# Both choices' rows loaded side by side and added by VectorE; the routed stage's first rows made inside attention's last group

**Trace summary.** One profiled execution on the slowest core, in us unless ns is written; L12 is line 12 of the kernel. 1 busy time (PEld: TensorE's weight loads), 2 busy tenths in 40 slices (PEclk: granted clock), 3 DMA queues, 4 the chain that ended last, 5 costly groups with the idle time before them and its releaser, 6 DMA issues.

```text
span 1718.6 us, 37365 instructions
## 1 busy us (share of the span) xinstructions
PE 1623.1 (94%) x12589; PEld 1550.6 (90%) x12590; DVE 1204.6 (70%) x2492; ACT 999.6 (58%) x1735; POOL 522.8 (30%) x597
## 2 busy tenths in 40 slices
PE   8999999999999989778777999999999999999998
PEld 7799999999999978777667999999999999999888
DVE  6677787777778866566545766766666667666587
ACT  5566666666655555344434566666666666666653
POOL 2553444223100013335543122222222222222231
PEclk9999999999999999798878999999999999999999
DMA  3234333111013252111213213113313322111596
GB/s 123 81 111 144 134 111 111 44 50 38 26 38 136 105 166 100 57 51 69 72 59 113 87 59 105 62 58 109 103 62 107 106 87 80 58 61 48 130 291 183
DMA packets 69610, 160.36 MB, mean 93 GB/s; under 512 B 12932, under 2 KB 17924, under 8 KB 68872
## 3 DMA queue, kind: packets, MB, share of 16 engines
q1 hardware_dynamic: 44872, 93.96, 15.8%
q0 software_dynamic: 23248, 62.97, 12.2%
q10 hardware_dynamic: 1392, 2.10, 0.3%
HBM read 90.75 MB, written 68.24 MB: 93 GB/s over the span
## 4 chain that ended last, share of the span: by engine, by line
PE 50%; DVE 4%; issue 4%; DMA 2%; another core or an unknown queue 2%; ACT 2%; DVEq 0%; ACTq 0%; SPq 0%; POOLq 0%
PE f_bank L917 30%; PE f_bank L31 5%; PE f_bank L33 5%; PE f_bank L32 5%; PE f_bank L899 2%; DMA w_all<-y_rows 1%; PE f_bank L890 1%; DMA y_rows<-more_rows,goes_to 1%; DVE f_prod L976 1%; DVE f_aT_lo L968 0%; ACT spare_rows L1380 0%; PE f_bank L1510 0%; PE f_bank L1508 0%; PE f_bank L1525 0%
## 5 line engine op out<-in xcount | busy, mean ns | idle before, releaser
L917 PE MATMUL f_bank<-f_xT_lo,w_cur_hi 128*128 128x256 f32 x1136 | 321.2, 283 | 0.0
L917 PE MATMUL f_bank<-f_xT_hi,w_cur_lo 128*128 128x256 f32 x1136 | 320.8, 282 | 0.0
L917 PE MATMUL f_bank<-f_xT_hi,w_cur_hi 128*128 128x256 f32 x1136 | 318.9, 281 | 0.4 <-ACT f_silu_g L954 0.4
L1346 POOL DMA_INDIRECT y_rows<-more_rows,goes_to x142 | 139.1, 980 | 434.5 <-ACT more_rows L1452 248.5
L976 DVE TENSOR_TENSOR f_prod<-f_silu_g,f_bank 128x512 f32<-128x512 f32 x206 | 141.6, 688 | 166.3 <-PE f_bank L917 104.6
L917 PE MATMUL f_bank<-f_xT_hi,w_shared 128*128 128x256 f32 x1024 | 215.7, 298 | 6.2 <-DVE f_xT_lo L1667 4.2
L1840 DVE TENSOR_TENSOR w_cur_lo<-w_all,w_cur_hi 128x1024 fp32r<-128x1024 f32 x142 | 173.5, 1222 | 62.3 <-ACT w_cur_hi L1414 61.4
L917 PEld LDWEIGHTS f_bank<-f_xT_hi,w_cur_hi 128*128 128x128 f32 x1136 | 215.7, 190 | 0.6 <-issue 0.6
L917 PEld LDWEIGHTS f_bank<-f_xT_hi,w_cur_lo 128*128 128x128 f32 x1136 | 213.3, 188 | 0.0
L917 PEld LDWEIGHTS f_bank<-f_xT_lo,w_cur_hi 128*128 128x128 f32 x1136 | 212.9, 187 | 0.0
L950 ACT ACTIVATE f_aT_hi<-f_prod 128x512 fp32r<-128x512 f32 x165 | 103.5, 627 | 163.3 <-DVE f_prod L976 146.6
(11 more groups left out here) (282 smaller groups left out, 4431.6 us busy)
## 6 DMA issues: line engine op xcount, KB each, us to landing
more_rows<-x_rows POOLq DMA_DIRECT2D x71, 260.0 KB, 2.9
XS<-in_x SPq DMA_DIRECT2D x32, 256.0 KB, 3.1
XR<-in_x SPq DMA_DIRECT2D x32, 256.0 KB, 2.8
x<-XR SPq DMA_DIRECT2D x32, 256.0 KB, 2.1
Z<-x SPq DMA_DIRECT2D x4, 2048.0 KB, 11.2
w_all<-y_rows SPq DMA_DIRECT2D x32, 256.0 KB, 5.9
w_all<-y_rows POOLq DMA_DIRECT2D x32, 256.0 KB, 6.5
out<-Z SPq DMA_DIRECT2D x31, 256.0 KB, 4.6
```

Source lines behind the costliest of these rows:

```text
L917: mm = pe.matmul(out[:, 2 * P * i:2 * P * i + 2 * P], w, x, start=(c == 0 and n == 0), stop=(c == HC - 1 and n == 2))
L1346: pool.indirect_dma_start(d.y_rows, bass.IndirectOffsetOnAxis(ap=goes_to[:, par, t:t + 1], axis=0), y[:, t, :], None).then_inc(y_sent[t], 16)
```

**Old kernel.**

| | us |
|---|---|
| median of 3 runs (lowest to highest) | 1717.81 (1712.23 to 1719.11) |
| profiled execution, its own time | 1720.16 |
| its span | 1718.6 |
| TensorE busy | 1623.1 (94%) |
| VectorE busy | 1204.6 (70%) |
| ScalarE busy | 999.6 (58%) |
| VectorE busy from 1619.0 to 1718.6 | 77.73 of 99.60 |
| TensorE busy in the same stretch | 85.57 |

**Computes.**

```python
# x: (4, 2048, 256) f32; c: (4, 256); 8 experts, 2 chosen; I = 512; one head of 128
mod = silu(c) @ wmod                       # sa, ca, ga, sb, cb, gb, 256 wide each
ga, gb = sign(ga) * max(|ga|, 0.25), sign(gb) * max(|gb|, 0.25)   # sign(0) = +1
h = layernorm(x) * (1 + ca) + sa
x = x + ga * attention(h)                  # q, k, v: 256 -> 128; softmax over 2048 keys; w_o
h = layernorm(x) * (1 + cb) + sb
shared = (silu(h @ gate.T) * (h @ up.T)) @ down.T
probs = sigmoid(h @ router_w.T + routing_bias)
scores, indices = top_k(probs, 2); scores /= sum(scores)
routed = sum over the two chosen experts e of
         scores_e * ((silu(h @ gate_w[e]) * (h @ up_w[e])) @ down_w[e])
out = x + gb * (shared + routed)
```

**Modification.** Rows 0 and 1 of the routed stage (two tiles each) are normalised by ScalarE, scaled and shifted by VectorE and turned by TensorE in attention's last group, into places that hold nothing of attention at that time; ScalarE also normalises rows 2 there. To that end several buffers get other addresses. The fillers of TensorE (`keep_busy`) are changed from 4 + 10 + 4 to 7. Rows 2 are turned inside the first gate and up product, behind the router's part. The last two groups' statistics move behind attention's block. At the end SyncE loads both choices' rows, each into its own half of `w_all`, and VectorE adds them; GpSimd's accumulating DMA is gone. The cut diff:

```diff
+                if G == ALL - 1:
+                    act.wait_ge(wo_split, 3 * NB)
+                    act.wait_ge(piece_out, 32 * PIECES)
+                    act.wait_ge(d.offset_done, 1)
+                    for b in d.first_half:
+                        act.wait_ge(d.x_loaded[b], 16)
...
                     rows_high(m + 1)
+                if G == ALL - 1:
+                    for m in range(2):
+                        normalise_rows(act, d, m)
                 high(G, 1, 1, 0, 2)
+            next_rows = s_pair[1][:, 512:1024]
+            normalise_rows(act, d, 2)
+            both_high(act, d, next_rows, 0, 0)
             output_high(ALL - 1)
+            both_high(act, d, next_rows, 1, 1)
...
+            next_rows = s_pair[1][:, 512:1024]
+            pe.wait_ge(exp_done, 4 * ALL)
             values(ALL - 1, 0)
+            turn_rows_of(pe, d, next_rows, 0)
             values(ALL - 1, 1)
+            pe.wait_ge(d.xT_lo_done, 1)
+            turn_rows_of(pe, d, next_rows, 1)
             project(ALL - 1)
-            keep_busy(pe, d, s_pair[0], 4)
+            keep_busy(pe, d, s_pair[0], 7)
...
+                if G == NG * (NB - 1) + 4:
+                    offsets(dve, d, 0, NB - 2)
...
+                if G == ALL - 1:
+                    dve.wait_ge(rows_moved, 32)
                 low(G, 1, 0, 0, 1)
                 low(G, 1, 0, 1, 1)
                 if G + 1 < ALL:
                     first_max(G + 1, 0)
-                if G >= 1:
+                if 1 <= G < ALL - 1:
                     residual(G - 1)
                 if G + 1 < ALL:
                     second_max(G + 1, 0)
+            scale_rows(dve, d, 0)
+            shift_rows(dve, d, 0)
             low(ALL - 1, 1, 1, 0, 2)
+            residual(ALL - 2)
+            scale_rows(dve, d, 1)
+            shift_rows(dve, d, 1)
+            both_low(dve, d, s_pair[1][:, 512:1024], 0, 0)
             denominators(ALL - 1)
-            residual_statistics(ALL - 2)
-            offsets(dve, d, 0, NB - 2)
             output_low(ALL - 1)
+            both_low(dve, d, s_pair[1][:, 512:1024], 1, 1)
             residual(ALL - 1)
-            residual_statistics(ALL - 1)
+
+            def last_statistics():
+                residual_statistics(ALL - 2)
+                residual_statistics(ALL - 1)
+
+            d.last_statistics = last_statistics
...
+def normalise_rows(act, d, m):
+
+    for part in range(2):
+        n = m + d.steps * part
+        act.activation(rows_at(d, m)[:, part, :], d.Z[:, d.home(n), :], ACT.Identity, scale=d.rstd[:, n:n + 1],
+                       bias=d.offset[:, n:n + 1]).then_inc(d.norm_done, 1)
+
+
+def scale_rows(dve, d, m):
+
+    dve.wait_ge(d.norm_done, 2 * m + 2)
+    dve.tensor_tensor(rows_at(d, m), rows_at(d, m), both_halves(d, m, 2), ALU.mult).then_inc(d.scaled_done, 1)
+
+
+def shift_rows(dve, d, m):
+
+    dve.wait_ge(d.scaled_done, m + 1)
+    dve.tensor_tensor(rows_at(d, m), rows_at(d, m), both_halves(d, m, 1), ALU.add).then_inc(d.rows_ready, 1)
+
+
+def turn_rows_of(pe, d, bank, m):
+
+    HC = (d.row - 4) // P
+    pe.wait_ge(d.rows_ready, m + 1)
+    for c in range(2 * HC):
+        mm = pe.transpose(bank[:, P * c:P * c + P], rows_at(d, m)[:, c // HC, P * (c % HC):P * (c % HC) + P], d.ident[:])
+    mm.then_inc(d.xT_mm, 1)
+
+
+def turned_both(bank):
+
+    return bank[:, 0:4 * P].rearrange("p (s c t) -> p s c t", s=2, c=2)
+
+
+def both_high(act, d, bank, m, k):
+
+    act.wait_ge(d.xT_mm, m + 1)
+    act.activation(both_rows(d.xT_hi, k), turned_both(bank), ACT.Copy).then_inc(d.xT_hi_done, 1)
+
+
+def both_low(dve, d, bank, m, k):
+
+    dve.wait_ge(d.xT_hi_done, m + 1)
+    dve.tensor_tensor(both_rows(d.xT_lo, k), turned_both(bank), both_rows(d.xT_hi, k).bitcast(F32),
+                      ALU.subtract).then_inc(d.xT_lo_done, 1)
...
+    BESIDE = range(8)
...
-        slots = d.w_all[:, 0, 0:SLOTS * C * H].bitcast(F32).rearrange("p (r t h) -> p r t h", r=SLOTS, t=C)
+        in_slots = lambda e: d.w_all[:, e, 0:SLOTS * C * H].bitcast(F32).rearrange("p (r t h) -> p r t h", r=SLOTS, t=C)
+        slots, second = in_slots(0), in_slots(1)
...
                 sp.dma_start(slots[:, k % SLOTS], y_v[0, :, n:n + C, :]).then_inc(y_in[k % SLOTS], 16)
+                if k % SLOTS in BESIDE:
+                    sp.dma_start(second[:, k % SLOTS], y_v[1, :, n:n + C, :]).then_inc(y_sum[k % SLOTS], 16)
...
             for k in range(CHUNKS):
+                if k % SLOTS in BESIDE:
+                    continue
                 n = C * chunk_order[k]
                 pool.wait_ge(y_in[k % SLOTS], 16 * (k // SLOTS + 1))
                 pool.dma_start(slots[:, k % SLOTS], y_v[1, :, n:n + C, :], accum_op=ALU.add
...
-            normalise(0)
-            normalise(1)
-            f.act_both_high(act, 0, 0)
-            normalise(2)
-            f.act_both_high(act, 1, 1)
...
-            keep_busy(pe, d, r_bank, 10)
-            turn(0)
-            keep_busy(pe, d, r_bank, 4)
-            turn(1)
             pe.wait_ge(router_split, 2)
             pe.wait_ge(d.shared_ready, 16)
             for n in range(ALL):
-                if n + 2 < ALL:
+                if 0 < n < ALL - 2:
                     turn(n + 2)
...
-                f.pe_pair_gate_up(pe, n, n, shared_weights, f.prod_done, n - 1, router(n) if routed else iter(()))
+                f.pe_pair_gate_up(pe, n, n, shared_weights, f.prod_done, n - 1,
+                                  chain(router(n), [lambda: turn(2)] if n == 0 else []) if routed else iter(()))
...
+            added = [0]
+
+            def add_second(k):
+                if k % SLOTS in BESIDE:
+                    dve.wait_ge(y_in[k % SLOTS], 16 * (k // SLOTS + 1))
+                    dve.wait_ge(y_sum[k % SLOTS], 16 * (k // SLOTS + 1))
+                    dve.tensor_tensor(slots[:, k % SLOTS], slots[:, k % SLOTS], second[:, k % SLOTS],
+                                      ALU.add).then_inc(second_added, 1)
+                    added[0] += 1
+                    dve.wait_ge(second_added, added[0])
+
             def gate_chunk(k):
+                if not ALL + FIRST <= C * chunk_order[k] < NT - C:
+                    add_second(k)
                 dve.wait_ge(y_sum[k % SLOTS], 16 * (k // SLOTS + 1))
                 c = chunk_order[k]
...
+                if (ALL + i) % C == 0:
+                    add_second(k)
...
-            scale(0)
-            shift(0)
-            scale(1)
-            shift(1)
-            f.dve_both_low(dve, 0, 0)
             scale(2)
             shift(2)
-            f.dve_both_low(dve, 1, 1)
+            d.last_statistics()
+            dve.wait_ge(d.stats1_done, NT)
             join_statistics(dve, d, NB - 1)
```

More of the change, by code:

```diff
@@ L7 @@
 from contextlib import ExitStack
+from itertools import chain
 import numpy as np
@@ L80, in attention_phase @@
         assert o + 2 * HC * GQ + 1024 + W <= 6 * W
-        XR = sb("XR", [P, 3, 2, H], F32)
+        prob = sb("prob", [P, 2, S], F32)
+        flat = prob[:, :, :].rearrange("p a s -> p (a s)")
+        assert nc.sbuf_base == d.h0_at
         wo_masked = sb("wo_masked", [P, H], F32)
         wo_gated = sb("wo_gated", [P, H], F32)
+        sign = sb("sign", [NB, H], F32)
+        piece_raw = sb("piece_raw", [P, W], F32)
+        cT = sb("cT", [P, HC, NB], F32)
+        ce = sb("ce", [P, HC, NB], F32)
+        mod_cols = sb("mod_cols", [P, 2, HC, NB], F32)
+        assert nc.sbuf_base >= d.h0_at + 4 * (d.steps // len(d.groups) + 3) * d.row
         wo_hi = sb("wo_hi", [P, 2, H], F32R)
+        assert nc.sbuf_base >= d.h0_at + 8 * (d.steps // len(d.groups)) * d.row
+        XR = sb("XR", [P, 3, 2, H], F32)
         wo_lo = sb("wo_lo", [P, 2, H], F32R)
@@ L87, in attention_phase @@
         mask_f = sb("mask_f", [P, 1], F32)
[L88 to L91, removed]
         stats = sb("stats", [P, 3, 2, 6], F32)
@@ L95, in attention_phase @@
         rstd = sb("rstd", [P, 3, 2], F32)
[L96 to L100, removed]
         wmod_rows = region("wmod_rows", [P, 2, HC, 512], F32, d.z_at + 4 * S * 5)
@@ L105, in attention_phase @@
         row_buf = XR[0:NB, :, :, :].rearrange("p a t h -> p (a t h)")[:, 0:4 * H].rearrange("p (k n) -> p k n", k=2)
[L107 to L110, removed]
         oT_hi = sb("oT_hi", [P, GQ], F32R)
@@ L117, in attention_phase @@
         rden = sb("rden", [P, 2, 2], F32)
-        piece_raw = sb("piece_raw", [P, W], F32)
+        pT_hi = sb("pT_hi", [P, RING, GQ], F32R)
+        pT_lo = sb("pT_lo", [P, RING, GQ], F32R)
+        early_hi = pT_hi[:, 0:NT, :].rearrange("p (m c) q -> p m c q", c=HC)
+        early_lo = pT_lo[:, 0:NT, :].rearrange("p (m c) q -> p m c q", c=HC)
+        assert nc.sbuf_base <= d.xT_at
+        qT_hi = sb("qT_hi", [P, QS, GQ], F32R)
+        qT_lo = sb("qT_lo", [P, QS, GQ], F32R)
+        assert nc.sbuf_base >= d.xT_at + 48 * H
         PIECES = len(d.matrices)
@@ L854, in gated_blocks @@
     f.y_bank = f.bank[4:6]
```

(65 more changed lines are left out.)

**Outcome.** Run time stayed within half a per cent, up by 0.5%.

The changed kernel takes 1724.92 us (median of 10 runs, 1720.49 to 1727.61), the kernel before 1716.32 us in the same comparison (10 runs, 1712.23 to 1719.11). The ratio is 1.005, 95% interval 1.0038 to 1.0062: 8.6 us slower.

A forecast was written before the change was run, and what follows sets the result against it. The prediction took TensorE to set the pace in late tiles before the change and VectorE after it. It summed 1717.8 - 7 (seam) + 11 (end) to about 1722 us, range 1711 to 1729.

The forecast's parts named there:

- 11 us for the end: At the end: 25.3 us of additions less 14.3 us of VectorE idle time leaves 11 us added.
- VectorE becomes what sets the pace at the end: Late pairs of tiles: three chunks to most pairs add 2.4 us, so VectorE and no longer TensorE sets the pace.
- The additions are worth 32 x 0.79 = 25.3 us of VectorE's time: At the end: 32 additions of 128x512 on VectorE, dependent pairs starting 0.79 us apart, add 25.3 us.
- 14.3 us of VectorE's idle time take them up: From 1619 us on: VectorE is idle 15.7 us, of which the last 1.4 can't be filled; 14.3 offsets the additions.
- TensorE keeps its clock: No clock term for the end; TensorE's full clock was named only at the seam, in the faster case, giving 9 us.
- The waits on the accumulating DMA are a gain: At the end: VectorE's 3.5 + 2.4 us of waits for w_all<-y_rows go, with TensorE standing behind it.
- The seam saves 7 us: From attention to the routed stage: the first gate product comes near 622 instead of 629.01, saving about 7 us.
- no other stage changes: Outside seam and end: the profile's sum sees no other stage changed, so no term was added.
- The sum: Whole kernel: 1717.8 - 7 + 11 = about 1722 us, from seam and end.

The follow-up runs named there:

- the seam's part alone: The changed kernel with the accumulating DMA put back for all eight slots, against the kernel before: 1713.75 us against 1716.46 us, ratio 0.998.

**Why the prediction was right, and where it was off.**

The changed kernel took 1724.92 us; 1722 us had been forecast, in a range of 1711 to 1729. The main cause of the slower time is the 32 additions that VectorE now makes at the end. With everything in place but the additions cut from 512 to 8 elements a partition, the kernel took 1713.5 us, 11.4 us less. With the accumulating DMA put back and no additions it took 1713.75 us. The end changed alone in the kernel before cost 11.9 us (1728.33 against 1716.46).

That the forecast came so near is in part luck: two terms of its sum were wrong in opposite directions, its 11 us for the end against 11.9 measured rests on an account of idle time that did not hold, and the 7 us of the seam were 2.7 in the whole.

- **VectorE becomes what sets the pace at the end.** Right for the last pairs of tiles. Such a pair takes 10.12 us from f_prod to f_prod where it took 9.15, and VectorE no longer waits there. Three additions 0.72 us apart are 2.16 us, less the 1.14 us that VectorE stood idle in a pair: 1.0 us. The Trainium skill, page "VectorE: DVE Perf Modes", section on the TRN2 errata, gives (N + 151) / 0.96 ns for such an fp32 addition, 691 ns for N = 512; the trace agrees, with 0.69 us. In the two pairs ahead of them it does not hold: with four additions each (4 x 0.72 = 2.9 us) they grow from 10.5 to 13.5 us, so that nothing of the additions is taken up, and VectorE still waits 1.2 us for TensorE in each.
- **The additions are worth 32 x 0.79 = 25.3 us of VectorE's time.** Too large. An addition and the multiplication behind it start 0.72 us apart, which makes 23.0 us; 0.79 was read from another pair of instructions.
- **14.3 us of VectorE's idle time take them up.** Wrong: this is the step of the forecast that failed. Counted over the end, VectorE's waits fell only from 20.4 us without additions to 10.2 us with all of them; 23.0 - 10.2 = 12.8 us are over, and the end grew by 12.5 us (120.3 against 107.8). With additions in every other slot the kernel took 1719.34 us, just halfway, though half of them, 11.5 us, would have fitted into the idle time. Idle time in the order of two engines that hand results to each other isn't free: the additions lie ahead of low parts that TensorE waits for (3.0 us without additions, 8.3 us with half of them, 10.7 us with all), and VectorE then waits for TensorE. The two errors, 25.3 for 23.0 and 14.3 for 10.2, offset each other in part, and so the 11 us forecast came near 11.9.
- **TensorE keeps its clock.** Not in the sum: the forecast has no term for the clock at the end, and it moved. Over the end TensorE's waits and gaps grew from 13.6 to 20.8 us, but its busy time for the same 750 products grew too, from 94.2 to 99.5 us, as the granted clock there fell from 0.97 to 0.92. In the earlier pairs TensorE stands 2.7 us waiting for a low part, and shortly after its products start 0.21 us apart instead of 0.12 for about 3.3 us. With narrow additions the granted clock stayed at 1.00 from 1605 to 1700 us. How much of the 12.5 us the clock costs is not shown, as no run holds it still; all that VectorE waits for TensorE over this end is 5.4 + 2.7 = 8.1 us, and a faster TensorE could shorten no more of VectorE's time than that.
- **The waits on the accumulating DMA are a gain.** Not shown as a gain of their own. They did go, 3.5 + 2.4 us of them. With narrow additions and no wait on a transfer the end took 107.3 us against 107.8; the narrow additions take up to 6.4 us themselves, so the gain lies between some 0.5 and 6.9 us. TensorE itself had not waited for a transfer before: all its waits at the end were on VectorE there too. TensorE's wait of 3.9 to 5.0 us for a sum from PSUM, behind the last tiles, is there with either way of loading, and VectorE waits for no transfer shortly ahead of it.
- **The seam saves 7 us.** Right in the trace: from attention's last projection but one to the first product of the next stage it takes 11.9 to 12.1 us in all five kernels with the change and 19.0 us in all six without. Too large in the whole time: the seam's part alone was 2.7 us faster (1713.75 against 1716.46, interval 0.5 to 6.4 us). The forecast said that no other stage changes. It does: the routed steps take 1.8 us more. Their work is the same; what differs is the places of buffers, which had to make room for the early rows. The 5.1 us that are left lie within the interval, and the other 2 us or so are not located. The profiles can't settle it: the two profiled executions are 6.6 us apart (1718.6 and 1712.0), but that of the kernel before was 3.8 us above its median, and the stage of router and shared expert alone took anything from 323.7 to 334.2 us in the eleven profiles.
- **The sum.** The two parts, 11.9 and -2.7 us, give 9.2; 8.6 us were measured, and 4 (11 - 7) had been forecast.

What share of the 8.6 us is the layout's can't be said in one number. The changed kernel with 64 empty bytes ahead of its buffers had a ratio of 1.0008 to the kernel before (0.9989 to 1.0027), with the same 12 us longer end; its value products in attention are faster, which is worth some 5 us. The kernel before with the step's turned rows and its other working buffers moved to where the changed kernel has them had 0.9898. So the sign of this change hangs on addresses as much as on its work. The additions are priced free of that: the kernels with wide, with narrow and with no additions have their buffers at the same addresses, and they differ by 11.4 and 11.2 us (1724.92 against 1713.5 and 1713.75, in two comparisons where the kernel before took 1716.32 and 1716.46).

**What to carry to other kernels.**

Work that moves from a queue onto an engine costs its start-to-start time, and in this kernel the engine's idle time took it up only where no other engine waited for what stood behind it in program order; look at what the next engine needs, not at the busy share. Look also at what the other engine's clock does once it has to wait. Cut the moved operation to a few elements, with its waits and transfers left in, and it says at once what it costs. When buffers move along with a change, look first at the mean of the most frequent matmuls in a stage that the change doesn't touch: 6 ns there were worth 19 us of this kernel's routed steps.

**What the runs showed of the hardware that was not expected.**

The pace of float32 products depends on where buffers lie. The routed steps run the same instructions in all kernels, at a granted clock of 1.00 from 960 to 1560 us. Their time, and the mean time of a product of the turned rows xT with the experts' weights:

| weights at | xT at | product | routed steps |
|---|---|---|---|
| 123328 | 175904 | 281 to 283 ns | 643.0 to 643.3 us |
| 123264 | 175904 | 280 ns | 638.7 us |
| 123328 | 210304 | 276 to 277 ns | 624.3 and 624.4 us |
| 123264 | 210304 | 283 ns | 644.9 to 645.0 us |
| 123328 | 210368 | 283 ns | 644.0 us |

The three lower lines differ by 64 bytes in one place or the other, and by 20 us. From the first line to the third, `more_rows` and the buffers of silu, prod and aT moved as well, so it isn't shown that it is xT's place that counts. The third was measured on two chips, and so was the first. The value products of attention went from 282 or 283 to 278 ns when the buffers behind the first 123264 bytes of a partition moved up by 64 bytes. One better placing of the working buffers made the whole kernel 18.0 us faster (1705.0 against 1723.02), more than either part of the change. Which rule the addresses follow, and which engine's accesses meet there, no run tells. The Trainium skill, page "SBUF — State Buffer", section "SBUF: two separate sides", says that "PE, ACT, and DVE's dedicated pair never wait on anyone"; whether the longer products come of a wait or of something else the traces don't show.

The chips differed too: the kernel before took 1716.46 us on one, 1723.02 us on another and 1733.45 us in its one run on a third.
